# A wrap-padded blur and a scored max pooling on 8 cores: the blur as products over tiles of 29 by 4 pixels, the pair weights summed by TensorE, and 64 pooled columns a half

## The chip, the cores and the metric

The kernel runs on 8 cores of one Trainium2 chip. Each core has its own engines: TensorE (PE, with its weight loads shown as PEld), VectorE (DVE), ScalarE (ACT), GpSimd (POOL) and SyncE (SP, which only issues transfers), and 16 DMA engines. No core waits for another. The metric is the device time of the slowest core in microseconds: a median of 258.75 us over 3 runs of the kernel before (258.1 to 258.77).

## The reference, cut to what matters

The input is x of shape (2, 256, 128, 128) in float32. Two steps are computed:

```python
x = x + L0(_gn(x))      # _gn: mean and variance over each of 32 groups of 8 channels
x = x + L1(_gn(x))

def L0(v):              # a 4 by 4 blur per channel, one kernel for all channels
    v = jnp.pad(v, 3, mode='wrap'); v = jnp.pad(v, (2, 1))      # on height and width
    return conv(v, flip(kernel), VALID)[:, :, 3:h-3, 3:w-3]

def L1(v):
    gap = mean(v, (2, 3))
    score = relu(gap @ w1.T + b1) @ w2.T + b2
    s = relu(score); q = clip(floor(s), 0, 5)      # a number per channel
    pools = [maxpool_same(v, k) for k in (1, 3, 5, 7, 9, 11, 13)]
    return (s - q) * pools[q + 1] + (q + 1 - s) * pools[q] + v
```

A channel's score needs the mean of every channel of the blurred and normalised picture, and those need the variance of the blurred groups. A core therefore also computes statistics of the 24 groups that are not its own.

## The kernel before, in words

A core owns 64 channels of one picture (8 groups). Its 128 partitions are 2 halves of the width by 64 channels; the right half is stored mirrored, so that both count columns from the outer edge to the middle. A tile of it (`own`, `pool_odd`, `pool_even`) has a column of 128 rows after the other. A max pool of window 2r+1 is made out of the one of radius r-1 by one maximum along the columns (`along`, L738, and L741 as well for radius 1) and one along the rows (L753, and L756 for radius 1). As each radius takes one more column across the middle, both halves carry 6 more columns of the other half: radius r is made for 70-r columns. The work goes in chunks of columns, `CUTS = [0, 16, 32, 48, 60]`, and VectorE does it all. `pool_even` lies in the same memory (`shared`) as the input of the blur.

**Loads.** SP issues, in this order (`FIRST_LOADS`): taps, constants, samples, then the own channels as `xt` (5 pieces, columns by rows, for the statistics and the pooling) and as `xc` (5 pieces, rows on the partitions, for the blur) interleaved, regions 0 to 4 of the other groups among them, and 5 parameter tensors.

**Blur.** GpSimd adds columns w and w+3 (L394, "outer") and w+1 and w+2 (L399, "inner"), which is allowed since the taps are symmetric; VectorE tests that symmetry (`mirrored`) and builds the two circulant matrices `circ` (L673, L675). TensorE multiplies each of the 70 columns twice with 128 by 128 matrices (L456, L457) into a ring of 4 PSUM banks of 4 columns. `add_blur` (L716, VectorE) adds a bank, scaled, to `own`. Radius 1 of the pooling follows per chunk. SP writes each finished chunk of radii 1 to 5 to a table in DRAM (L336); radius r may overwrite its buffer once the table of radius r-2 is written.

**Statistics of the other groups.** Per group ScalarE packs a region (L572), TensorE multiplies its patches with their surroundings in 4 column blocks of 32 (L477), ScalarE copies the 98 sums per partition out (L580), GpSimd multiplies them with 3 sets of weights `pair_w` (L423), ScalarE sums these with 3 activations (L585). ScalarE issues the load of region g+5 after the copy of group g. Groups 0 to 5 stand between blur banks (`WOVEN`), the other 18 behind. ScalarE also squares the own channels after the blur (L594).

**Score and output.** After radius 4 VectorE works out the score in steps between pooling instructions (L790 to L853). GpSimd then issues 8 gathers (L439, an indirect DMA each), two for each quarter of the columns, out of the tables, by the channel's q. Gather 0 needs the tables of columns 0 to 15 of radius 5. There are 5 slots for them in the memory of the regions. TensorE sums 40 columns with 4 diagonal matrices (L536), VectorE the last 24 (L894, L899), ScalarE takes the banks out (L641), SP stores.

Of the kernel before, what the change touches and what calls it, by code (L numbers as in the profile page):

```python
# [28 lines left out]
U32 = mybir.dt.uint32  # L29
ALU = mybir.AluOpType  # L30
# [3 lines left out]
P = 128  # L34
# [6 lines left out]
KS = 4  # L41
# [13 lines left out]
COLS = HALF + POOLS  # L55
# [6 lines left out]
XT_CUTS = [0, 16, 32, 48, 64, 70]  # L62
XC_CUTS = [0, 12, 27, 42, 57, 73]
OUTER_CUTS = [0] + [k - (KS - 1) for k in XC_CUTS[1:]]

CUTS = [0, 16, 32, 48, 60]
# [29 lines left out]
PAIRS = 8  # L96
# [4 lines left out]
WOVEN = {5: 1, 8: 1, 11: 1, 14: 1, 16: 1, 17: 1}  # L101
# [6 lines left out]
SUMMED = {g: 0 for g in range(7)} | {g: 2 for g in range(9, 15)}  # L108

INNER_AT = 8  # L110

FIRST_LOADS = ["xt0", "xc0", "xt1", "xc1", "xt2", "xt3", "xc2", "xt4", "xc3", "region0", "xc4", "region1", "region2", "region3", "region4"]
# [22 lines left out]
C_SHIFT = 0  # L135
C_GROUP = C_SHIFT + KS * P
# [5 lines left out]
LCONST = C_ADDR + 1  # L142


def host_constants():
# [4 lines left out]
    shifts = [np.roll(eye, a - BACK, axis=0) for a in range(KS)]  # L150
# [7 lines left out]
    parts = [*shifts, same_group, same_channel, lag_col.reshape(P, -1), lag_row.reshape(P, -1), thresholds, addresses]  # L158
# [3 lines left out]
def build(nc, groups_x, samples, own_t, own_c, taps_in, w1_in, w1_own_in, b1_in, w2_in, b2_in, consts, out):  # L162
    ctx = ExitStack()
    with ctx:
# [13 lines left out]
        row_shift = [cst[:, C_SHIFT + a * P:C_SHIFT + (a + 1) * P] for a in range(KS)]  # L178
# [3 lines left out]
        thresholds, addresses = cst[:, C_THRESH:C_ADDR], cst[:, C_ADDR:LCONST]  # L182
# [12 lines left out]
        circ = sb("circ", [P, KS, P])  # L195
# [14 lines left out]

        own = sb("own", [P, COLS + 1, H])
        pool_odd = sb("pool_odd", [P, COLS + 1, H])
        outer = pool_odd
        shared = sb("shared", [P, XCOLS * P])
        blur_in = shared[:].rearrange("p (k m) -> p k m", m=P)
        pool_even = shared[:, 0:(COLS + 1) * H].rearrange("p (w h) -> p w h", h=H)
# [20 lines left out]
        pairs = [sb(f"pairs{i}", [P, NEAR]) for i in range(PAIRS)]  # L237
        weighted = [sb(f"weighted{i}", [P, 3, NEAR]) for i in range(2)]
        sums = sb("sums", [P, 4, OTHERS])
# [8 lines left out]
        lag_tmp = weighted[0][:].rearrange("p w (r n) -> p w r n", r=NR)  # L248
        mirror_row, mirrored = sb("mirror_row", [P, 2 * KS]), sb("mirrored", [P, 1], U32)
# [18 lines left out]
        circ_ready = sem("circ_ready")  # L268
# [6 lines left out]
        mirror_known, reloaded = sem("mirror_known"), sem("reloaded")  # L275
        outer_ready, inner_ready = sem("outer_ready"), sem("inner_ready")
# [3 lines left out]
        weighted_done, summed = sem("weighted_done"), sem("summed")  # L280
# [7 lines left out]
        FILLS = 9  # L288
# [11 lines left out]
        def _(sp):  # L300
# [12 lines left out]
            sp.dma_start(cst[:], consts).then_inc(consts_in, 16)  # L313
            sp.dma_start(sample, samples).then_inc(sample_in, 16)
            for name in FIRST_LOADS:
                load(name)
# [32 lines left out]
        def _(pool):  # L349
# [19 lines left out]
            nc.gpsimd.memset(lag_cols[:], 0.0).then_inc(fills, 1)  # L369

# [20 lines left out]
            for i in range(len(xc_in)):  # L391
                pool.wait_ge(xc_in[i], 16)
                a, b = OUTER_CUTS[i], OUTER_CUTS[i + 1]
                tt(outer[:, 1 + a:1 + b], blur_in[:, a:b], blur_in[:, a + KS - 1:b + KS - 1], ALU.add).then_inc(outer_ready, 1)  # L394
                if i:

                    pool.wait_ge(outer_ready, i + 1)
                    pool.wait_ge(inner_ready, i)
                    tt(blur_in[:, a:b], blur_in[:, a + 1:b + 1], blur_in[:, a + 2:b + 2], ALU.add).then_inc(inner_ready, 1)  # L399
            pool.wait_ge(inner_ready, len(xc_in))  # L400
# [5 lines left out]
            flat_tmp = weighted[1][:].rearrange("p w n -> p (w n)")[:, 0:3 * KS * NC].rearrange("p (k n) -> p k n", n=NC)  # L406
# [4 lines left out]
            for d in range(KS):  # L411
# [3 lines left out]
                if d:  # L415
                    after(tt(pair_w[:], pair_w[:], lag_tmp, ALU.add))
            flat_pairs = pair_w[:].rearrange("p w r n -> p w (r n)")
            for g in range(OTHERS):

                pool.wait_ge(pairs_out, g + 1)  # L420
                if g >= 2:
                    pool.wait_ge(summed, g - 1)
                tt(weighted[g % 2][:], flat_pairs, pairs[g % PAIRS][:].unsqueeze(1).to_broadcast([P, 3, NEAR]),  # L423
                   ALU.mult).then_inc(weighted_done, 1)

# [17 lines left out]
        def _(pe):  # L443
            def blur(n, paired):

                if n >= CONV_RING:
                    pe.wait_ge(blurred, n - CONV_RING + 1)
                cols = range(n * BANK_COLS, min(COLS, (n + 1) * BANK_COLS))
                for i, (a, b) in enumerate(zip(OUTER_CUTS, OUTER_CUTS[1:])):
                    if paired and cols[0] < b and cols[-1] >= a:  # L450
                        pe.wait_ge(inner_ready, i + 1)
                for w in cols:
                    i = w - cols[0]
                    dst = conv_ps[n % CONV_RING][:, i * H:(i + 1) * H]
                    if paired:
                        nc.tensor.matmul(dst, blur_in[:, w, :], circ[:, 1, :], start=True, stop=False)  # L456
                        mm = nc.tensor.matmul(dst, outer[:, 1 + w, :], circ[:, 0, :], start=False, stop=True)  # L457
                        continue

                    for half in range(2):  # L460
                        mine = slice(half * OWN, (half + 1) * OWN)
                        for j in range(KS):
                            mm = nc.tensor.matmul(dst[mine], blur_in[:, w + j, mine], circ[:, KS - 1 - j if half else j, :],
                                                  start=(j == 0), stop=(j == KS - 1))
                mm.then_inc(conv_done, 1)
# [497 lines left out]
```

## Time and profile before

| What | Value |
| --- | --- |
| median of 3 runs | 258.75 us |
| the profiled execution's own time | 258.1 us |
| its span on the slowest core (core 5) | 256.3 us |
| spans of the 8 cores | 240.9 to 256.3 us |
| PE busy | 131.2 us (51%) |
| DVE busy | 215.5 us (84%) |
| ACT busy | 78.8 us (31%) |
| POOL busy | 164.0 us (64%) |
| DMA | 62.46 MB, mean 244 GB/s |

"Busy" is the time in which an engine had an instruction running, an instruction's waits inside it (for a port, say) included. The span is from the first to the last instruction. 1.8 us of the execution's time lie outside it. An engine can be busy 84% of the time and still leave the end to others: the chain of waits tells what each stage waited for.

### The profile page before, as it was taken

How to read it: one execution, taken by the hardware profiler on the slowest of the kernel's cores; microseconds unless marked ns; L12 is line 12 of the kernel's file. 1: busy time of each engine (PE TensorE's matmuls, PEld its weight loads, DVE VectorE, ACT ScalarE, POOL GpSimd, SP SyncE). 2: the span in 40 equal slices, each digit the busy share in tenths (PEclk: the TensorE clock that was granted, in tenths of full speed). 3: DMA queues.
4: the chain of work that ended last, by engine and by line, in shares of the span. 5: the costliest groups of instructions: out<-in, count | busy, mean ns of one | idle time of the engine just before them, and what ended most of it. 6: DMA issues, size and time to landing. Idle time of an engine off the chain costs nothing.

```text
span 256.3 us, 4674 instructions; the slowest of 8 cores (240.9 to 256.3 us)
## 1 busy us (share of the span) xinstructions
PE 131.2 (51%) x1914; PEld 100.2 (39%) x1914; DVE 215.5 (84%) x189; ACT 78.8 (31%) x266; POOL 164.0 (64%) x120
## 2 busy tenths in 40 slices
PE   0000808990597945475625554522006972039994
PEld 0000808990597935364624443422002430014441
DVE  0944998899999999999999999999999999912540
ACT  2000005114014654986476643452004000001332
POOL 5776899999999994379999624383006099941000
PEclk9999985997599997979795895595555899556999
DMA  5999999433307375999999999975333994199867
GB/s 132 303 328 336 330 333 325 141 120 118 164 3 281 120 269 140 277 258 281 333 317 287 318 322 314 353 287 218 120 164 113 326 283 98 10 341 422 292 256 318
DMA packets 11687, 62.46 MB, mean 244 GB/s; under 512 B 1936, under 2 KB 2064, under 8 KB 7824
## 3 DMA queue, kind: packets, MB, share of 16 engines
q1 hardware_dynamic: 7776, 39.41, 44.8%
q10 hardware_dynamic: 2736, 14.34, 19.1%
q0 software_dynamic: 1152, 8.39, 9.5%
q8 instruction: 17, 0.28, 0.4%
q14 instruction: 6, 0.05, 0.1%
HBM read 36.96 MB, written 25.17 MB: 242 GB/s over the span
## 4 chain that ended last, share of the span: by engine, by line
DVE 42%; issue 22%; DMA 16%; PE 15%; POOL 2%; SPq 1%; ACT 0%; POOLq 0%
DVE along L738 12%; DMA ring<-pool_tables,addr 9%; DVE pool_odd L753 8%; DMA own<-in_own_t 8%; DVE shared L753 6%; DVE along L741 6%; PE conv_ps L536 4%; DVE own L716 4%; PE pair_ps L536 3%; PE conv_ps L456 3%; PE conv_ps L457 2%; DVE pool_odd L756 2%; DVE own_ex L704 2%; POOL ring L439 2%; PE shift_ps L536 1%
## 5 line engine op out<-in xcount | busy, mean ns | idle before, releaser
L423 POOL TENSOR_TENSOR weighted<-pair_w,pairs 128x294 f32<-128x294 f32 x24 | 55.1, 2318 | 26.0 <-ACT pairs L580 16.0
L477 PE MATMUL pair_ps<-ring 128*32 128x98 f32 x1536 | 47.9, 283 | 35.2 <-ACT pairs L580 24.1
L477 PEld LDWEIGHTS pair_ps<-ring 128*32 128x32 f32 x1536 | 42.0, 126 | 40.3 <-ACT ring L572 30.9
L439 POOL DMA_INDIRECT ring<-pool_tables,addr x8 | 25.8, 3228 | 35.5 <-DVE addr L839 17.9
L456 PE MATMUL conv_ps<-circ,shared 128*128 128x128 f32 x140 | 31.3, 310 | 27.0 <-DVE shared L696 13.5
L456 PEld LDWEIGHTS conv_ps<-circ,shared 128*128 128x128 f32 x140 | 24.5, 219 | 28.2 <-DVE own L716 14.1
L738 DVE TENSOR_TENSOR along<-pool_odd 128x2048 f32<-128x2048 f32 (+4 forms) x15 | 33.0, 2219 | 0.1
L572 ACT ACTIVATE ring<-ring,neg_shift 128x1024 f32<-128x1024 f32 x24 | 27.9, 1162 | 15.8 <-DMA ring<-in_groups_x 15.6
L753 DVE TENSOR_TENSOR shared<-along 128x2048 f32<-128x2048 f32 (+4 forms) x15 | 31.8, 2138 | 0.0
L753 DVE TENSOR_TENSOR pool_odd<-along 128x2048 f32<-128x2048 f32 (+4 forms) x15 | 31.4, 2100 | 0.2
L457 PE MATMUL conv_ps<-circ,pool_odd 128*128 128x128 f32 x140 | 30.0, 299 | 0.0
L457 PEld LDWEIGHTS conv_ps<-circ,pool_odd 128*128 128x128 f32 x140 | 24.3, 217 | 0.0
L585 ACT ACTIVATE weighted<-weighted 128x98 f32<-128x98 f32 x72 | 19.7, 275 | 14.5 <-POOL weighted L423 14.2
L738 DVE TENSOR_TENSOR along<-shared 128x2048 f32<-128x2048 f32 (+3 forms) x10 | 21.9, 2194 | 0.0
L394 POOL TENSOR_TENSOR pool_odd<-shared 128x1920 f32<-128x1920 f32 (+2 forms) x5 | 19.9, 3981 | 2.8 <-DMA shared<-in_own_c 2.7
L399 POOL TENSOR_TENSOR shared<-shared 128x1920 f32<-128x1920 f32 (+1 forms) x4 | 19.2, 4810 | 1.6 <-DVE shared L696 1.4
L899 DVE SCALAR_TENSOR_TENSOR own<-ring,col,own 128x1024 f32<-128x1024 f32 x6 | 7.4, 1281 | 14.2 <-DMA ring<-pool_tables,addr 14.2
L641 ACT ACTIVATE own<-conv_ps,own_add 128x512 f32<-128x512 f32 x6 | 4.1, 687 | 45.6 <-PE conv_ps L536 45.6
L580 ACT COPY pairs<-pair_ps 128x98 f32<-128x98 f32 x24 | 5.5, 227 | 37.0 <-PE pair_ps L477 37.0
L741 DVE TENSOR_TENSOR along<-along,own 128x2048 f32<-128x2048 f32 (+2 forms) x5 | 15.3, 3054 | 0.2
L738 DVE TENSOR_TENSOR along<-own 128x2048 f32<-128x2048 f32 (+2 forms) x5 | 14.5, 2901 | 0.2
L585 ACT ACTIVATION_READ_ACCUMULATOR weighted<-weighted 128x1 f32 x72 | 13.5, 188 | 0.0
(146 smaller groups left out, 208.5 us busy)
## 6 DMA issues: line engine op xcount, KB each, us to landing
ring<-in_groups_x ACTq DMA_DIRECT2D x19, 737.0 KB, 10.9
pool_tables<-pool_odd SPq DMA_DIRECT2D x9, 1024.0 KB, 8.6
pool_tables<-shared SPq DMA_DIRECT2D x6, 1024.0 KB, 8.5
own<-in_own_t SPq DMA_DIRECT2D x4, 1024.0 KB, 17.1
ring<-in_groups_x SPq DMA_DIRECT2D x5, 737.0 KB, 29.8
shared<-in_own_c SPq DMA_DIRECT2D x3, 960.0 KB, 24.2
pool_tables<-pool_odd SPq DMA_DIRECT2D x3, 768.0 KB, 12.2
out<-own SPq DMA_DIRECT2D x2, 1024.0 KB, 5.7
```

What stands on the lines that cost most here:

```text
L394: tt(outer[:, 1 + a:1 + b], blur_in[:, a:b], blur_in[:, a + KS - 1:b + KS - 1], ALU.add).then_inc(outer_ready, 1)
L423: tt(weighted[g % 2][:], flat_pairs, pairs[g % PAIRS][:].unsqueeze(1).to_broadcast([P, 3, NEAR]), ALU.mult).then_inc(weighted_done, 1)
L439: pool.indirect_dma_start(gather_slot(n, i), None, tables[n].rearrange("r p w (h a) -> (r p w h) a", a=1), bass.IndirectOffsetOnAxis(addr[ ...
L456: nc.tensor.matmul(dst, blur_in[:, w, :], circ[:, 1, :], start=True, stop=False)
L457: mm = nc.tensor.matmul(dst, outer[:, 1 + w, :], circ[:, 0, :], start=False, stop=True)
L477: mm = nc.tensor.matmul(dst[mine], packed[g % PACKS][:, n * PATCH:(n + 1) * PATCH], region[g % TILES][:, r:r + NR, c:c + NC], start=(turn ...
L536: return nc.tensor.matmul(out_ps[bank_no % len(out_ps)][:], circ[:, term, :], src, start=start, stop=stop)
L572: nc.scalar.activation(dst, src, ACT.Identity, bias=neg_shift[:, g:g + 1], accum_out=sums[:, 3, g:g + 1]).then_inc(pack_done, 1)
L585: ins = nc.scalar.activation(weighted[g % 2][:, s], weighted[g % 2][:, s], ACT.Identity, accum_out=sums[:, s, g:g + 1])
L738: k = stepped(tt(dst, src[:, a:b], src[:, a + 2:b + 2], ALU.max))
L741: k = stepped(tt(dst, dst, src[:, a + 1:b + 1], ALU.max))
L753: ins = tt(dst, src[:, :, 0:H], src[:, :, 2:H + 2], ALU.max)
```

## The change

It does five things.

1. The blur's input is laid out as tiles: 29 rows by 4 columns of pixels (116) on the partitions, 17 tiles across by 5 down, 64 channels by 2 halves behind. A bank of 4 output columns is 5 row tiles by 2 halves by 2 products (its own tile of columns and the next one), with matrices `blur_mat` that the host lays out out of the taps. The sums of L394 and L399, the test of symmetry, the reload branch and `circ` go. `xc` is now 5 pieces of 116 partitions, cut at tiles 0, 2, 5, 9, 13 and 17.
2. SP's order is: taps, constants, all 4 pieces of `xt`, `blur_mat` (116 partitions), samples, then `xc0 xc1 region0 region1 xc2 region2 region3 xc3 region4 xc4`, parameters.
3. Each half pools 64 columns at every radius, in chunks cut at 0, 8, 16, 32, 48, 60. For the last chunk it needs one column of the other half: SP copies it by two DMAs of 64 partitions (`exchange`), once out of `own` and once out of each radius. VectorE waits for it before `along` of the last chunk.
4. The products of pairs are kept for all groups (`pairs`), and TensorE sums them at the end with 98 products of 3 columns in 4 column blocks; VectorE picks the diagonal (`group_sums`) as a first, new step of the score. GpSimd's L423 and ScalarE's L585 go.
5. Seven groups instead of six stand between blur banks, of which there are 16 instead of 18.

```diff
-COLS = HALF + POOLS
+COLS = HALF
-XT_CUTS = [0, 16, 32, 48, 64, 70]
-XC_CUTS = [0, 12, 27, 42, 57, 73]
+XT_CUTS = [0, 16, 32, 48, 64]
+TCOL = BANK_COLS
+TILE_COLS = -(-XCOLS // TCOL)
+ROW_TILES = 5
+OROWS = -(-H // ROW_TILES)
+IROWS = OROWS + KS - 1
+TPIX = IROWS * TCOL
+XC_CUTS = [0, 2, 5, 9, 13, 17]
-CUTS = [0, 16, 32, 48, 60]
+CUTS = [0, 8, 16, 32, 48, 60]
-WOVEN = {5: 1, 8: 1, 11: 1, 14: 1, 16: 1, 17: 1}
+WOVEN = {4: 1, 6: 1, 8: 1, 10: 1, 12: 1, 14: 1, 15: 1}
+FIRST_LOADS = ["xt0", "xt1", "xt2", "xt3"]
+THEN_LOADS = ["xc0", "xc1", "region0", "region1", "xc2", "region2", "region3", "xc3", "region4", "xc4"]
...
+        blur_mat = sb("blur_mat", [TPIX, 2, MAT_COLS])
+        blur_in = shared[0:TPIX].rearrange("p (t r m) -> p t r m", r=ROW_TILES, m=P)
...
+            def exchange(buf):
+                for half in range(2):
+                    mine, other = slice(half * OWN, (half + 1) * OWN), slice((1 - half) * OWN, (2 - half) * OWN)
+                    sp.dma_start(buf[mine, COLS + 1], buf[other, COLS]).then_inc(neighbour_in, 16)
...
+                    if radius == 1 and c == CHUNKS - 1:
+                        sp.wait_ge(blurred, BANKS)
+                        exchange(own)
                     sp.wait_ge(pool_chunk, (radius - 1) * CHUNKS + c + 1)
+                    if c == CHUNKS - 1:
+                        exchange(pool_buf[buf])
...
+                for i, (a, b) in enumerate(zip(XC_CUTS, XC_CUTS[1:])):
+                    if a in (n, n + 1):
+                        pe.wait_ge(xc_in[i], 16)
+                for r in range(ROW_TILES):
+                    a, b = r * OROWS, min((r + 1) * OROWS, H)
+                    for ahead, first in ((0, 0), (1, 1)):
+                        for half in range(2):
+                            mm = nc.tensor.matmul(dst[mine, first:outs, a:b], blur_in[:, n + ahead, r, mine], mat,
+                                                  start=(ahead == 0), stop=(ahead == 1))
...
-            for i in range(len(xc_in)):
-                tt(outer[:, 1 + a:1 + b], blur_in[:, a:b], blur_in[:, a + KS - 1:b + KS - 1], ALU.add)
-                    tt(blur_in[:, a:b], blur_in[:, a + 1:b + 1], blur_in[:, a + 2:b + 2], ALU.add)
-                tt(weighted[g % 2][:], flat_pairs, pairs[g % PAIRS][:].unsqueeze(1).to_broadcast([P, 3, NEAR]),
+            pe.wait_ge(weights_ready, 1)
+            pe.wait_ge(pairs_out, OTHERS)
+            for n in range(NEAR):
+                turn, array = divmod(n, ARRAYS)
+                mm = nc.tensor.matmul(pair_ps[0][array * GROUP_PAD:(array + 1) * GROUP_PAD, 0:3], pairs[:, :, n], flat_pairs[:, :, n],
+                                      start=(turn == 0), stop=(n + ARRAYS >= NEAR))
...
+                if c == CHUNKS - 1:
+                    dve.wait_ge(neighbour_in, 32 * radius)
...
+                dve.wait_ge(weighted, 1)
+                tt(group_sums[:], pair_ps[0][:, 0:3].unsqueeze(2).to_broadcast([P, 3, OTHERS]),
+                   pick_group.unsqueeze(1).to_broadcast([P, 3, OTHERS]), ALU.mult).then_inc(picked, 1)
```

## Rows read from the trace of the kernel before

**Rows 1.** The page, busy time of each engine (share of the span), instructions

```profile
PE 131.2 (51%) x1914; PEld 100.2 (39%) x1914; DVE 215.5 (84%) x189; ACT 78.8 (31%) x266; POOL 164.0 (64%) x120
```

**Rows 2.** The page, the chain that ended last, by engine

```profile
DVE 42%; issue 22%; DMA 16%; PE 15%; POOL 2%; SPq 1%; ACT 0%; POOLq 0%
```

**Rows 3.** DVE's timeline: start us, us, engine, line, operation, tiles; two pooling instructions

```profile
48.07 6.51 DVE L738 TENSOR_TENSOR along<-own 128x2048 f32<-128x2048 f32 x1
...
114.53 2.86 DVE L753 TENSOR_TENSOR shared<-along 128x2048 f32<-128x2048 f32 x1
```

**Rows 4.** POOL's timeline beside them

```profile
52.51 6.47 POOL L399 TENSOR_TENSOR shared<-shared 128x2048 f32<-128x2048 f32 x1
...
113.22 29.46 POOL L423 TENSOR_TENSOR weighted<-pair_w,pairs 128x294 f32<-128x294 f32 x12 [0.77 <-ACT weighted L585]
```

**Rows 5.** DVE's timeline: a blur's additions, radius 1's last chunk, radius 6, its end

```profile
66.10 2.71 DVE L716 SCALAR_TENSOR_TENSOR own<-conv_ps,own_r,own 128x512 f32<-128x512 f32 x4
...
103.34 1.36 DVE L738 TENSOR_TENSOR along<-own 128x1152 f32<-128x1152 f32 x1
104.74 1.36 DVE L741 TENSOR_TENSOR along<-along,own 128x1152 f32<-128x1152 f32 x1
...
203.69 4.48 DVE L738 TENSOR_TENSOR along<-pool_odd 128x2048 f32<-128x2048 f32 x2
208.10 2.28 DVE L753 TENSOR_TENSOR shared<-along 128x2048 f32<-128x2048 f32 x1
...
221.63 3.68 DVE L894 SCALAR_TENSOR_TENSOR own<-shared,col,own 128x1024 f32<-128x1024 f32 x3
```

**Rows 6.** DVE's timeline: where it waited for pieces 1 and 2 of xt

```profile
18.05 2.47 DVE L697 BATCH_NORM_STATS2 bn<-own 128x6 f32<-128x512 f32 x4 [3.38 <-DMA own<-in_own_t]
23.91 2.53 DVE L696 TENSOR_TENSOR shared<-shared 128x1152 f32<-128x1152 f32 x1 [3.39 <-DMA own<-in_own_t]
```

**Rows 7.** The page, DMA queues of SP and ACT: packets, MB, share of 16 engines

```profile
q1 hardware_dynamic: 7776, 39.41, 44.8%
q10 hardware_dynamic: 2736, 14.34, 19.1%
```

**Rows 8.** Windows: from:to, busy time of each engine, then granted clock, DMA share, GB/s

```profile
30.00:36.00 6.00, 2.25 (x20) 2.07 (x18) 5.42 (x7) 0.00 (x0) 5.92 (x3) 1.00 1.00 336
...
246.00:256.00 10.00, 6.47 (x16) 2.53 (x14) 0.97 (x1) 1.70 (x3) 0.00 (x0) 0.96 0.78 315
```

**Rows 9.** The chain in order of time: start us, us; blur products, warm and cold

```profile
31.07 0.22 PE conv_ps L456 x2
...
41.06 0.43 PE conv_ps L456 x2
```

**Rows 10.** PE's timeline: one group's products, and 4 banks of one output term

```profile
48.96 1.59 PE L477 MATMUL pair_ps<-ring 128*32 128x98 f32 x64
...
235.14 3.60 PE L536 MATMUL conv_ps<-shared,circ 128*128 128x512 f32 x8
```

**Rows 11.** DMA issues: KB each, median us from issue to landing, last chunks of odd radii

```profile
pool_tables<-pool_odd SPq DMA_DIRECT2D x3, 256.0 KB, 12.0
```

**Rows 12.** POOL's timeline on core 5, the third gather

```profile
205.62 16.71 POOL L439 DMA_INDIRECT ring<-pool_tables,addr  x1 [8.05 <-DMA pool_tables<-pool_odd]
```

**Rows 13.** POOL's timeline on core 4, the fourth gather

```profile
203.93 1.90 POOL L439 DMA_INDIRECT ring<-pool_tables,addr  x1 [0.31 <-issue]
```

**Rows 14.** The cores view, core 4

```profile
core 4: 241.5 us, clock 0.816
```

**Rows 15.** DVE's timeline around steps of the statistics and of the score

```profile
156.27 0.15 DVE L872 RECIPROCAL own_r<-own_std 128x1 f32<-128x1 f32 x1
...
178.69 2.28 DVE L738 TENSOR_TENSOR along<-shared 128x2048 f32<-128x2048 f32 x1
...
194.47 2.28 DVE L753 TENSOR_TENSOR pool_odd<-along 128x2048 f32<-128x2048 f32 x1
```

More of the change, by code:

```diff
@@ L70, with cut @@
 TABLES = POOLS - 1
-def cut(radius, c):
-    return CUTS[c], CUTS[c + 1] if c + 1 < CHUNKS else COLS - radius
+def cut(c):
+    return CUTS[c], CUTS[c + 1] if c + 1 < CHUNKS else HALF
 LAG = KS - 1
@@ L141 @@
 C_ADDR = C_THRESH + QMAX
-LCONST = C_ADDR + 1
+C_PICK = C_ADDR + 1
+LCONST = C_PICK + OTHERS
 def host_constants():
@@ L236, in build @@
         neg_shift = sb("neg_shift", [P, OTHERS])
-        pairs = [sb(f"pairs{i}", [P, NEAR]) for i in range(PAIRS)]
-        weighted = [sb(f"weighted{i}", [P, 3, NEAR]) for i in range(2)]
-        sums = sb("sums", [P, 4, OTHERS])
+        pairs = sb("pairs", [P, GROUP_PAD, NEAR])
+        setup_tmp = sb("setup_tmp", [P, 3, NEAR])
+        chan_sums = sb("chan_sums", [P, OTHERS])
+        group_sums = sb("group_sums", [P, 3, OTHERS])
         fin = sb("fin", [P, 5, OTHERS])
@@ L313, in _ @@
             sp.dma_start(cst[:], consts).then_inc(consts_in, 16)
+            for name in FIRST_LOADS:
+                load(name)
+            sp.dma_start(blur_mat[:], blur_mats).then_inc(mats_in, 16)
             sp.dma_start(sample, samples).then_inc(sample_in, 16)
-            for name in FIRST_LOADS:
+            for name in THEN_LOADS:
                 load(name)
@@ L369, in _ @@
             nc.gpsimd.memset(lag_cols[:], 0.0).then_inc(fills, 1)
+            nc.gpsimd.memset(pairs[:, OTHERS:GROUP_PAD], 0.0).then_inc(fills, 1)
             nc.gpsimd.memset(lag_w[:], 0.0)
@@ L443, in _, with blur @@
         def _(pe):
-            def blur(n, paired):
+            def blur(n):
                 if n >= CONV_RING:
                     pe.wait_ge(blurred, n - CONV_RING + 1)
[L448 to L464, printed above, removed]
+                for i, (a, b) in enumerate(zip(XC_CUTS, XC_CUTS[1:])):
+                    if a in (n, n + 1):
+                        pe.wait_ge(xc_in[i], 16)
+                outs = min(TCOL, COLS - n * TCOL)
+                dst = conv_ps[n % CONV_RING][:].rearrange("p (w h) -> p w h", h=H)
+                for r in range(ROW_TILES):
+                    a, b = r * OROWS, min((r + 1) * OROWS, H)
+                    for ahead, first in ((0, 0), (1, 1)):
+                        if first >= outs:
+                            continue
+                        for half in range(2):
+                            mine = slice(half * OWN, (half + 1) * OWN)
+                            mats = blur_mat[:, half].rearrange("p (o q) -> p o q", q=OROWS)
+                            mat = mats[:, TCOL:TCOL + outs - 1, 0:b - a] if ahead else mats[:, 0:outs, 0:b - a]
+                            mm = nc.tensor.matmul(dst[mine, first:outs, a:b], blur_in[:, n + ahead, r, mine], mat,
+                                                  start=(ahead == 0), stop=(ahead == 1))
                 mm.then_inc(conv_done, 1)
@@ L618, in _ @@
                     load_region(g + TILES)
-                for _ in range(SUMMED.get(g, 1)):
-                    sum_weighted(next(sums_to_take))
                 for _ in range(SQUARED.get(g, 0)):
@@ L764, in _ @@
             for c in range(CHUNKS):
-                while bank_no * BANK_COLS < cut(1, c)[1] + 1:
+                made_for = cut(c)[1] + 1 if c < CHUNKS - 2 else COLS
+                while bank_no * BANK_COLS < made_for:
                     add_blur(bank_no)
@@ L903, in _, with lay_out_taps @@
                         ins.then_inc(out_ready, 1)
+def lay_out_taps(kernel):
+    flipped = kernel[::-1, ::-1]
+    mats = np.zeros((IROWS, TCOL, 2, 2 * TCOL - 1, OROWS), np.float32)
+    for ahead in range(2):
+        for o in range(ahead, TCOL):
+            for c in range(TCOL):
+                j = c - o + TCOL * ahead
+                for q in range(OROWS):
+                    if 0 <= j < KS:
+                        mats[q:q + KS, c, 0, o + (TCOL - 1) * ahead, q] = flipped[:, j]
+                        mats[q:q + KS, c, 1, o + (TCOL - 1) * ahead, q] = flipped[:, KS - 1 - j]
+    return mats.reshape(TPIX, 2, MAT_COLS)
 def lay_out(x, kernel, w1, b1, w2, b2):
```

175 lines of the change are left out of this document (62 added, 113 removed).

## The prediction

> **What bounds the kernel now.** Read the page first: VectorE is busy 84% of the span and GpSimd 64% [rows 1], and the chain that ended last runs most through VectorE, with much "issue", which here lies mostly between pooling instructions that follow one another [rows 2]. So VectorE's stream of maxima, from its first blur addition to the end of radius 6 at 221.63 us [rows 5], sets when the last gathers can be used, and a tail of 256.3 - 221.6 = 34.7 us follows.
>
> Next, VectorE's timeline beside GpSimd's. The same instruction on 2048 elements takes 6.51 us at 48.07, 2.86 us at 114.53 [rows 3] and 2.28 us in radius 6 (two of them 4.41 us apart, so 2.20 each) [rows 5]. At 48 to 61 us both engines take turns: GpSimd's 6.47 us at 52.51 and VectorE's 6.51 us are each a wait and then the work. At 114 GpSimd runs L423 without a pause, 12 in 29.46 us [rows 4]. In radius 6 GpSimd has no tensor work. What GpSimd does for the blur and the pairs is therefore paid by VectorE.
>
> Then the loads: VectorE waits for xt until 18.05 and 23.91 us [rows 6], with all 16 DMA engines full at 336 GB/s [rows 8].
>
> **The change, part by part.** I lay VectorE's new stream out in absolute time, up to the end of radius 6, T (221.6 before).
>
> *Pooling without GpSimd beside it.* From radius 6 [rows 5]: 17.94 us for 64 columns twice in 10 instructions, so 0.1326 us a column and 0.08 an instruction. With 6 chunks 12 instructions: 18.0 us a radius, 5 radii 90.0 us. Radius 1: its instructions wait for one another, 1.40 us for 9 columns (103.34 to 104.74), so 0.20 an instruction. A chunk of 8 columns is 4 x (1.06 + 0.20) = 5.1 us, of 16 9.3, of 12 7.2, of 4 2.9. A bank's addition is 0.67 us (4 in 2.71, overlapping), 16 banks. Small steps: the score took 194.47 - 178.69 - 4 x 2.20 = 7.0 us between pooling instructions, the steps from 156.27 on seven times 0.17 = 1.2 us [rows 15]; the new step (0.3) with the wait for TensorE's product of it (1.3, estimated by two such short steps and a hand over) and the memset: 10.1 us in all.
>
> *What is computed no more.* The 6 columns of overlap are in these sums. ScalarE's L585 and GpSimd's sums go; ScalarE waited most of the time anyway, so I count nothing for it.
>
> *xt first.* Up to xt1 3.76 MB are issued before, up to xt2 5.79 MB; VectorE got them at 18.05 and 23.91, so 2.9 us a MB. Now xt3 stands at 4.49 MB: 20.2 us. Statistics end at about 23.3. Not on the path, as TensorE's blur comes later.
>
> *The blur's loads.* This is where I choose. All transfers of the trace have 128 partitions. ScalarE's 19 took 2736 packets, SP's 54 took 7776: both 144 each [rows 7], which is 16 x 9: eight rows and a completion on each of 16 engines, whatever the size. So transfers are dealt in equal shares of whole rows. xc and blur_mat have 116 = 4 x 29 rows. Equal whole shares exist on 4 engines at most. Bounds: 16 engines (as every row), or 4. I take 4, since no share in the trace is uneven. The engines' rate is 336/16 = 21.0 GB/s each with reads alone, and 315/(0.78 x 16) = 25.2 in the tail [rows 8]; with 12 of 16 idle nothing else limits the four, so I take 25. Those four carry, after xt3: blur_mat 42 KB, samples 25, xc0 149: 8.6 us, so xc0 at 28.8. xc1 (223 KB) at 37.7. Regions 0 and 1 (47 KB each an engine) and xc2 (297) at 53.4. Regions 2, 3, xc3 and two regions that ScalarE issues after groups 0 and 1: 72.9. Region 4, xc4 and two more: 90.5.
>
> The Trainium skill (page DMA: Bandwidth & Descriptors, section on why a DMA increments its semaphore by 16) says that a transfer runs on the largest number of engines up to 16 that divides its outermost dimension, with 100 partitions on 10; by that rule 116 run on 4. The packet rows agree for 128 and show nothing for other counts.
>
> *The blur's products.* A bank is 20 products of 78 to 104 columns (1792 columns) in two halves of 64. L456's pair of instructions for 128 columns is 0.22 us warm and 0.43 cold [rows 9]. One half after the other that is 3.1 warm, 6.0 cold; side by side 1.5 and 3.0. The 32-column products of L477 do run beside each other: 32 x 98 columns in 1.59 us [rows 10] against 5.4 in a row. I take 1.9 and 3.8; each bank that follows a wait for xc is cold.
>
> *VectorE's stream then.* Bank 2 is there about 45 us, chunk 0 until 50. Bank 4 needs xc2: 57.2, chunk 1 until 63. Bank 8 needs xc3: 76.7, chunk 2 until 86.7. Bank 12 needs xc4: 90.5 + 3.8 = 94.3, + 0.7 + 9.3 = 104.3 for chunk 3. Chunk 4 with three banks: 2.0 + 7.2 = 113.5.
>
> *The neighbour's column, radius 1.* SP issues it behind the table of chunk 4, VectorE needs it at once. The nearest row is a last chunk of a table, issued right behind another: 12.0 us to landing [rows 11]. Bounds 4 and 12, I take 9: 122.5. Chunk 5: 125.4. In radii 2 to 6 the copy has 18.0 - 2.9 = 15.1 us until it is needed, over 12.0: hidden, with 3 us to spare.
>
> T = 125.4 + 90.0 + 10.1 = 225.5, 3.9 us later than before.
>
> *Pair weights.* 196 short instructions; L477 takes 24 ns for each of 64, 0.15 us each is the upper end (half a bank of 0.3): 5 to 29 us. The last regions are issued from about 106 us on, 12 of 0.755 MB at 168 to 336 GB/s, so all are in at 134 to 160. VectorE asks at about 178. Hidden; at both upper ends 11 us would show.
>
> *The gathers.* On core 5 the third gather's issue took 16.71 us [rows 12] and ended 0.7 us after 221.63, the first non-maximum [rows 5]: GpSimd gets no turn in a stream of maxima. Before, gathers 0 and 1 went out during the score steps. Now gather 0 waits for chunks 0 and 1 of radius 5, which land after the score's last step, in the stream. All 8 then go out at T, and TensorE has 8 more banks to do behind it, 2 x 3.55 = 7.1 us [rows 10]. The tail is 41.8.
>
> The Trainium skill (SBUF — State Buffer, two separate sides) holds that GpSimd cannot write descriptors while VectorE holds the shared ports. Core 5 agrees, core 4, below, does not.
>
> Sum: span 225.5 + 41.8 = 267.3, and 1.8 outside it: **269.1 us**, against 258.1 of the profiled execution. The runs' median is 0.3% above that, which I leave.
>
> **Rivals.**
>
> A. *Sixteen engines after all.* Then xc0 lands at 23.6, xc1 at 26.1, xc4 at 47 (2.9 us a MB) and VectorE never waits for them: first additions 32 to 37, radius 1 at 84.6 + 9, T = 93.6 + 90.0 + 10.1 = 193.7. Span 193.7 + 41.8 = 235.5, time **237.3 us**: faster. For it: every trace row has 16 engines. Against: none has 116 rows. It decides at the front alone: below xc4 at about 80 us the whole is faster than before.
>
> B. *Gathers get through.* On core 4 the fourth gather was issued in 1.90 us in the middle of radius 6 [rows 13], and that core's span was 241.5 [rows 14], a tail of 20.9. If that held on all 8 cores: 225.5 + 20.9 + 1.8 = **248 us**. Against: the slowest core counts and six of eight are at 253 to 256.
>
> C. *The neighbour's column late in each radius.* VectorE now writes 4.19 MB of tables in 18 us, 233 GB/s, beside the regions. If the copy lands after 20 us rather than 12, each of 5 radii waits 5 us: **294 us**. Against: the regions are in by 160.
>
> **How the numbers follow.** Four engines, gathers held back, copies hidden: 0.66, own range 256 to 284 (21 GB/s an engine adds 13 us; a short exchange and 27 GB/s take 10). A 0.14, B 0.08, C 0.08, others 0.04. Range 240 to 285: it takes in B and leaves out A's middle and C. Faster by over 0.3% (about what can be told from no change): A, B and the low end of the first, 0.28; within 0.3% 0.03; slower 0.69.
>
> **What would show it.** Four engines: q1's packets about 9300, with 120 and not 132 or so for each transfer of 116 rows; a DMA share near 0.25 to 0.5 between 25 and 85 us; PE waiting for xc2, xc3 and xc4 at about 53, 73 and 90. Pooling: 2.28 us for 2048 elements from the first chunk on, 18 us a radius. The exchange: one wait of 4 to 12 us before the last chunk of radius 1, none later. The pair weights: DVE does not wait for them. The gathers: the first issue ends right after the first L894. The prediction is wrong if the blur's loads all land before 50 us, or if radius 2 to 5 take over 20 us each.

## The result and the profile after

The changed kernel takes 286.38 us (median of 4 runs, 283.1 to 291.2) against 258.43 us for the kernel before on the same chip: a ratio of 1.097, 95% interval 1.089 to 1.105. Two of the four runs fell in a slower state, in which the cores of one die lag, and the other two took 283.1 and 284.7 us (283.9 in the middle); the ratios in this document are of runs outside that state, the medians of all runs. The forecast was 269.1 us with a range of 240 to 285. The sign and the main mechanism were as forecast, the size was not: 11 us slower were forecast and 28 measured, and the median lies 1.4 us outside the range. The profiled execution took 283.14 us, with a span of 281.1 us on core 1. Its page:

```profile
PE 131.6 (47%) x2472; PEld 102.2 (36%) x2472; DVE 170.5 (61%) x182; ACT 59.0 (21%) x122; POOL 55.5 (20%) x88
...
DMA  6995652723847924999994999999213810399988
...
q1 hardware_dynamic: 9312, 39.66, 42.6%
q10 hardware_dynamic: 2736, 14.34, 17.2%
...
DMA 40%; DVE 18%; SPq 17%; PE 16%; issue 7%; ACT 0%; ACTq 0%; POOLq 0%; DVEq 0%
```

VectorE's busy time fell from 215.5 to 170.5 us and GpSimd's from 164.0 to 55.5 [rows 1], and the kernel is slower all the same. The chain says why: it ran 42% through VectorE [rows 2] and now runs 40% through DMA and 17% through SP's own queue. In the DMA row slices 4 to 15 (28 to 112 us) mostly show 2 to 8 tenths.

TensorE's timeline shows when each piece of the blur's input came, as start, duration, and in brackets the wait and what ended it:

```profile
30.53 3.26 PE L461 MATMUL conv_ps<-blur_mat,shared 116*64 116x104 f32 x40 [30.53 <-DMA shared<-in_own_c]
43.52 6.33 PE L461 MATMUL conv_ps<-blur_mat,shared 116*64 116x104 f32 x120 [7.03 <-DMA shared<-in_own_c]
61.41 3.25 PE L461 MATMUL conv_ps<-blur_mat,shared 116*64 116x104 f32 x40 [11.56 <-DMA shared<-in_own_c]
81.38 3.25 PE L461 MATMUL conv_ps<-blur_mat,shared 116*64 116x104 f32 x40 [7.60 <-DMA shared<-in_own_c]
98.87 3.26 PE L461 MATMUL conv_ps<-blur_mat,shared 116*64 116x104 f32 x40 [2.64 <-DMA shared<-in_own_c]
```

Five pieces, five waits. The windows of the same stretch (from:to, busy times, granted clock, DMA share, GB/s) stood at 1.00 and 336 GB/s before [rows 8]:

```profile
24.00:30.00 6.00, 0.00 (x0) 0.00 (x0) 0.00 (x0) 0.00 (x0) 4.86 (x7) 1.00 0.28 97
...
42.00:48.00 6.00, 4.49 (x77) 4.49 (x79) 0.75 (x1) 1.25 (x2) 0.00 (x0) 1.00 0.27 102
48.00:60.00 12.00, 1.84 (x48) 1.69 (x44) 6.31 (x6) 1.27 (x2) 0.00 (x0) 0.72 0.53 139
```

A share of 0.27 is little over four engines of sixteen. SP's own timeline shows the queue filling up behind them: an instruction of SP that issues a transfer lasted 0.39 us at the start and lasts up to 9.33 us here.

```profile
34.42 5.47 SPq L311 DMA_DIRECT2D shared<-in_own_c  x1
39.93 9.33 SPq L316 DMA_DIRECT2D ring<-in_groups_x  x1
49.30 4.15 SPq L311 DMA_DIRECT2D shared<-in_own_c  x1
...
121.77 1.55 SPq L336 DMA_DIRECT2D own<-own  x2
```

The last piece was issued only at 49.30 us and came at 98.87. VectorE's timeline gives the rest of the path, up to T, the end of radius 6 (221.63 before [rows 5]):

```profile
136.10 0.69 DVE L700 TENSOR_TENSOR along<-own 128x512 f32<-128x512 f32 x1 [14.73 <-DMA own<-own]
...
139.15 2.36 DVE L700 TENSOR_TENSOR along<-pool_odd 128x1024 f32<-128x1024 f32 x2
...
157.05 0.17 DVE L836 TENSOR_REDUCE own_sq_sum<-small_ps 128x1 f32<-128x16 f32 x1
...
195.85 0.23 DVE L753 TENSOR_TENSOR group_sums<-pair_ps,cst 128x72 f32<-128x72 f32 x1 [2.23 <-PE pair_ps L517]
...
240.44 2.48 DVE L861 SCALAR_TENSOR_TENSOR own<-shared,col,own 128x1024 f32<-128x1024 f32 x2
```

A wait of 14.73 us for the neighbour's column, which SP had asked for at 121.77; radius 2 in 17.9 us (139.15 to 157.05); 2.23 us for the pair weights. The first gather on GpSimd, and the one behind it:

```profile
215.80 25.57 POOL L438 DMA_INDIRECT ring<-pool_tables,addr  x1 [186.46 <-DMA pool_tables<-pool_odd]
241.64 0.94 POOL L438 DMA_INDIRECT ring<-pool_tables,addr  x1 [0.27 <-issue]
```

It was issued 24.6 us before T and ended 0.9 us behind it, with the first instruction that is no maximum. The tail is 281.1 - 240.4 = 40.7 us.

### The profile page after: what moved, and what is told of

It reads as the page before. It is cut to its first block, busy times and chain, and to the rows that moved or that the text cites. A ratio compares the mean times of both kernels' runs of the same rounds, so it can differ in the third digit from the quotient of the medians.

```text
span 281.1 us, 5573 instructions; the slowest of 8 cores (272.4 to 281.1 us)
## 1 busy us (share of the span) xinstructions
PE 131.6 (47%) x2472; PEld 102.2 (36%) x2472; DVE 170.5 (61%) x182; ACT 59.0 (21%) x122; POOL 55.5 (20%) x88
## 3 DMA queue, kind: packets, MB, share of 16 engines
q1 hardware_dynamic: 9312, 39.66, 42.6%
q0 software_dynamic: 1152, 8.39, 8.9%
## 4 chain that ended last, share of the span: by engine, by line
DMA 40%; DVE 18%; SPq 17%; PE 16%; issue 7%; ACT 0%; ACTq 0%; POOLq 0%; DVEq 0%
DMA shared<-in_own_c 18%; DMA ring<-pool_tables,addr 11%; SPq L316 10%; PE conv_ps L533 7%; DVE along L700 7%; SPq L311 6%; DMA ring<-in_groups_x 5%; DMA own<-own 5%; DVE pool_odd L715 3%; DVE shared L715 2%; PE pair_ps L475 2%; PE pair_ps L533 2%; DVE along L703 2%; PE pair_ps L517 1%; DMA pool_tables<-pool_odd 1%
## 5 line engine op out<-in xcount | busy, mean ns | idle before, releaser
L461 PE MATMUL conv_ps<-blur_mat,shared 116*64 116x104 f32 (+3 forms) x640 | 35.0, 278 | 61.3 <-DMA shared<-in_own_c 59.4
L475 PEld LDWEIGHTS pair_ps<-ring 128*32 128x32 f32 x1536 | 44.6, 133 | 41.2 <-ACT ring L569 21.7
L461 PEld LDWEIGHTS conv_ps<-blur_mat,shared 116*64 116x64 f32 x640 | 33.1, 165 | 63.1 <-issue 55.8
L676 DVE SCALAR_TENSOR_TENSOR own<-conv_ps,own_r,own 128x512 f32<-128x512 f32 x16 | 11.6, 747 | 37.7 <-PE conv_ps L461 37.7
L715 DVE TENSOR_TENSOR pool_odd<-along 128x1024 f32<-128x1024 f32 (+3 forms) x18 | 28.2, 1574 | 0.2
L715 DVE TENSOR_TENSOR shared<-along 128x1024 f32<-128x1024 f32 (+3 forms) x18 | 28.1, 1573 | 0.0
L700 DVE TENSOR_TENSOR along<-pool_odd 128x1024 f32<-128x1024 f32 (+3 forms) x18 | 28.1, 1573 | 0.1
L533 PE MATMUL conv_ps<-ring,diag 128*128 128x512 f32 x24 | 12.5, 675 | 29.8 <-DMA ring<-pool_tables,addr 29.8
L700 DVE TENSOR_TENSOR along<-shared 128x1024 f32<-128x1024 f32 (+3 forms) x12 | 18.8, 1572 | 0.0
L655 DVE BATCH_NORM_STATS2 bn<-own 128x6 f32<-128x512 f32 x16 | 9.9, 681 | 7.6 <-DMA own<-in_own_t 7.6
L582 ACT ACTIVATE shift_ps<-own,own_neg 128x512 f32<-128x512 f32 x16 | 11.1, 693 | 2.3 <-issue 1.3
```

What stands on the lines that cost most here:

```text
L461: mm = nc.tensor.matmul(dst[mine, first:outs, a:b], blur_in[:, n + ahead, r, mine], mat, start=(ahead == 0), stop=(ahead == 1))
L475: mm = nc.tensor.matmul(dst[mine], packed[g % PACKS][:, n * PATCH:(n + 1) * PATCH], region[g % TILES][:, r:r + NR, c:c + NC], start=(turn ...
L533: return nc.tensor.matmul(out_ps[bank_no % len(out_ps)][:], diag[:, term, :], src, start=start, stop=stop)
L582: nc.scalar.activation(squares, own[:, 1 + n * SQ:1 + (n + 1) * SQ], ACT.Square, bias=own_neg[:], accum_out=own_sq[:, n:n + 1]).then_inc(s ...
L676: stt(mine, conv_ps[n % CONV_RING][:, 0:(b - a) * H].rearrange("p (w h) -> p w h", h=H), own_r[:], mine, ALU.mult, ALU.add).then_inc(blurr ...
L700: k = stepped(tt(dst, src[:, a:b], src[:, a + 2:b + 2], ALU.max))
```

## The experiments

The theory held three parts: the loads of 116 rows run over 4 engines and cost some 30 us; the neighbour's column is late because it stands behind table writes; the gathers are shut out by the stream of maxima.

**1. The blur's loads on 128 rows.** `own_c` and `blur_mats` are padded with 12 rows that nothing multiplies.

```diff
-  sp.dma_start(blur_in[:, a:b], own_c[:, a:b])            # 116 rows
+  sp.dma_start(blur_rows_in[:, a:b], own_c[:, a:b])       # 128 rows
```

> The changed kernel with one edit: the blur's input and its matrices are stored with 128 rows instead of 116 (12 rows of padding that no product reads), so their 6 loads have 128 partitions. Theory (the 116 rows ran on 4 engines, and that alone set the front): 144 packets for each of the six, the last piece of xc lands near 50 us instead of 98.7, VectorE no longer waits for banks, radius 1 ends near 99, all else as in the changed kernel (101.5 us from there to the end of radius 6, tail 40.7): about 243 us. Rival (the front is slow for another reason: the tile products on a cold TensorE, or xc behind xt): banks still come 8 to 10 us apart, 265 us or more.

Measured: 252.13 us, ratio to before 0.963 (0.951 to 0.975), though it moves more bytes. Its page, a window, and SP's, VectorE's and GpSimd's timelines:

```profile
q1 hardware_dynamic: 9456, 40.20, 45.4%
...
24.00:36.00 12.00, 1.00 0.98 331
...
88.18 1.49 SPq L338 DMA_DIRECT2D own<-own  x2
...
100.76 0.69 DVE L702 TENSOR_TENSOR along<-own 128x512 f32<-128x512 f32 x1 [12.97 <-DMA own<-own]
...
202.79 3.73 DVE L863 SCALAR_TENSOR_TENSOR own<-shared,col,own 128x1024 f32<-128x1024 f32 x3
...
178.14 25.57 POOL L440 DMA_INDIRECT ring<-pool_tables,addr  x1 [146.38 <-DMA pool_tables<-pool_odd]
```

The six loads each have 144 packets now where they had 120 (9456 - 9312 = 6 x 24), and the engines are full. The loads cost 286.4 - 252.1 = 34 us. Without them the rest of the change makes the kernel faster, by 3.7%. It also shows the two late waits undiminished: 12.97 us for the neighbour, 25.57 us for a gather. It is 9 us above the 243 expected. On the slowest core (span 249.0 us) T came at 202.79 us, 2.3 later than expected, and the tail was 46.2 us instead of 40.7, for which no cause was found; the other seven cores have spans of 238.9 to 245.3 us.

**2. The same bytes, cut as 112 and 4 rows.** No padding; each load of `own_c` becomes two.

```diff
-  sp.dma_start(blur_in[:, a:b], own_c[:, a:b])
+  sp.dma_start(blur_in[0:112, a:b], own_c[0:112, a:b])
+  sp.dma_start(blur_in[112:TPIX, a:b], own_c[112:TPIX, a:b])
```

> The changed kernel with each of the five loads of own_c cut into 112 rows and 4 rows, the same bytes, no padding. Theory: the transfer of 116 rows went over 4 engines alone because 116 divides by 4 and not by 8 or 16; 112 divides by 16, so the bulk goes over 16 engines at once and the kernel takes about the time of the padded one: 250 to 258. In the packets of SyncE's queue: 112+16 and 4+4 in place of 116+4 for each of five loads. Rival: not the count of rows but the layout (rows of 116 of 4.6 KB and more, more transfers in SyncE's queue) is what is slow: 275 to 290.

Measured: 254.95 us, ratio to before 0.985 (0.978 to 0.993). The page, the window, the neighbour:

```profile
q1 hardware_dynamic: 9392, 39.66, 49.8%
...
24.00:36.00 12.00, 1.00 1.02 253
...
109.17 0.69 DVE L701 TENSOR_TENSOR along<-own 128x512 f32<-128x512 f32 x1 [14.14 <-DMA own<-own]
```

The packets are 9312 - 5 x 120 + 5 x (112 + 16 + 4 + 4) = 9392, exactly. Two transfers in place of one, the same 39.66 MB, and 283.9 - 255.0 = 29 us are back. So it is the number of rows and neither their layout nor their bytes. The bulk on 16 engines moves only 253 GB/s here against 331 with 128 rows; why, this run does not tell.

**3. The kernel before, its loads of `own_c` cut as 116 and 12 rows.** This puts the suspected cost alone into the old kernel.

> The kernel before with one edit: each load of xc is issued as two, of 116 and of 12 partitions, same bytes. If 116 rows run on 4 engines: the DMA share falls to about a quarter between 35 and 60 us, the last piece of xc lands near 65 us instead of 40, xt waits behind it on those four engines by some 5 us, and the whole is 5 to 15 us slower. If they were dealt over 16 engines: the same time as before within 1 us.

Measured: 290.14 us, ratio 1.120 (1.105 to 1.134): 32 us slower where 5 to 15 were expected. A window, and VectorE's and SP's timelines:

```profile
36.00:48.00 12.00, 1.00 0.31 103
...
30.19 2.47 DVE L698 BATCH_NORM_STATS2 bn<-own 128x6 f32<-128x512 f32 x4 [14.20 <-DMA own<-in_own_t]
...
45.57 3.02 DVE L697 TENSOR_TENSOR shared<-shared 128x1152 f32<-128x1152 f32 x1 [12.90 <-DMA own<-in_own_t]
...
4.63 0.51 SPq L309 DMA_DIRECT2D own<-in_own_t  x1
...
15.67 14.05 SPq L306 DMA_DIRECT2D shared<-in_own_c  x1
```

The expectation had priced only the blur's input. But VectorE waited 14.20 and 12.90 us for pieces 1 and 2 of `xt`, where it had waited 3.38 and 3.39 [rows 6]. Piece 1 goes over 16 engines and was issued at 4.63 us, behind the first pieces of 116 and 12 rows. It came at 30.19, 25.6 us later; in the kernel before it took 15.0 us (3.06 to 18.05). So a transfer on few engines also delays the transfers over all 16 that stand behind it in its queue, probably in the share of them that those few carry. SP was later stuck for 14.05 us at the issue of a small piece, but both pieces that VectorE waited for had been issued before that.

**4. The neighbour's column of radius 1 asked for ahead of chunk 4's table**, on top of experiment 1.

```diff
-                    if radius == 1 and c == CHUNKS - 1:
+                    if radius == 1 and c == CHUNKS - 2:
```

> e1 and one more edit: SP issues the neighbour's column out of own before the table of chunk 4, as soon as all banks are added, 7 us earlier. Theory (the 14.7 us were the copy's issue behind the table plus a queue of transfers on the same engines): VectorE waits 7 to 8 us less, the time falls by as much. Rival (the wait is set by the regions' loads on the other queue): the wait stays over 10 us.

Measured: 246.86 us, ratio 0.949 (0.939 to 0.960), against 0.963 for experiment 1: some 3.6 us less where 7 to 8 were expected. SP's and VectorE's timelines:

```profile
80.35 1.78 SPq L338 DMA_DIRECT2D own<-own  x2
...
91.29 0.69 DVE L702 TENSOR_TENSOR along<-own 128x512 f32<-128x512 f32 x1 [3.80 <-DMA own<-own]
...
134.80 0.69 DVE L702 TENSOR_TENSOR along<-shared 128x512 f32<-128x512 f32 x1 [7.37 <-DMA shared<-shared]
```

The wait fell from 12.97 to 3.80 us. But the column still came 10.9 us after it was asked for, against 12.6 in experiment 1 (over the eight cores 9.9 against 12.8 on average). It was asked for at 80.35 us instead of 88.18, and that is most of the gain; having no table of chunk 4 ahead of it is worth 3 us at most. And 7.37 us came back in radius 3, where in experiment 1 there was no such wait; probably the tables now meet the regions' loads there. T moved only from 202.79 to 200.79.

**5. Two pauses for GpSimd**, on top of experiment 4: GpSimd counts each gather that it has issued, and VectorE waits for 2 ahead of radius 6 and for 4 after three of its chunks.

```diff
+                    nc.gpsimd.memset(mark[:, k:k + 1], 0.0).then_inc(issued, 1)
...
+                if radius == POOLS:
+                    dve.wait_ge(issued, 2)
...
+                    if radius == POOLS and c == 2:
+                        dve.wait_ge(issued, 4)
```

> e3 and one more edit: VectorE waits before radius 6 until GpSimd has issued gathers 0 and 1, and after chunk 2 of radius 6 until gathers 2 and 3 are issued. Theory (GpSimd gets no turn in the stream of maxima, any pause lets it in): the issue of gather 0 ends in the first pause instead of 25 us later, VectorE loses 3 to 8 us in the pauses, the tail after radius 6 shrinks from 41 to 21 to 28 us, the whole is 7 to 14 us faster than e3. Rival (the tail is bound by the gathers' transfers and TensorE's 8 banks in any case): within 3 us of e3.

Measured: 232.63 us, ratio 0.899 (0.890 to 0.909). GpSimd's and VectorE's timelines:

```profile
179.46 7.58 POOL L442 DMA_INDIRECT ring<-pool_tables,addr  x1 [149.85 <-DMA pool_tables<-pool_odd]
187.34 0.94 POOL L442 DMA_INDIRECT ring<-pool_tables,addr  x1 [0.19 <-issue]
188.58 1.88 POOL L442 DMA_INDIRECT ring<-pool_tables,addr  x1 [0.19 <-issue]
...
188.43 2.36 DVE L705 TENSOR_TENSOR along<-pool_odd 128x1024 f32<-128x1024 f32 x2 [2.42 <-POOL mark L444]
...
206.51 3.68 DVE L870 SCALAR_TENSOR_TENSOR own<-shared,col,own 128x1024 f32<-128x1024 f32 x3
```

The span is 230.3 us, so the tail is 23.8 us. One pause of 2.42 us brought the ratio from 0.949 to 0.899, some 13 us. The third gather went out in 1.88 us although VectorE was back in its maxima, and two more right behind it as well; the second pause was never needed.

**6. Chunk 4's table held back behind the neighbour's column in every radius**, on top of experiment 5.

```diff
+                    if c == CHUNKS - 2:
+                        continue
                     sp.wait_ge(pool_chunk, (radius - 1) * CHUNKS + c + 1)
                     if c == CHUNKS - 1:
                         exchange(pool_buf[buf])
+                    for t in ((c - 1, c) if c == CHUNKS - 1 else (c,)):
```

> The e4 kernel, but the write of chunk 4's table is held by SyncE until chunk 5 is pooled and the neighbour's column of that radius has been asked for. Theory: the small copy from half to half lands late because it queues behind table writes of 0.5 MB on the same 16 engines; with the last write ahead of it some 3 us older, the wait of 7.4 us in radius 3 falls under 2 us and the kernel takes 224 to 230 us against 232.6. Rival: the copy is late for another reason (loads of the groups' regions in the same stretch), so nothing changes: 231 to 234; or the delayed table writes hold the first gather and cost it back: 233 to 238.

Measured: 226.27 us, ratio 0.876 (0.869 to 0.883), the fastest version of this case. VectorE's and SP's timelines and a window:

```profile
132.24 0.69 DVE L709 TENSOR_TENSOR along<-shared 128x512 f32<-128x512 f32 x1 [5.66 <-DMA shared<-shared]
...
97.02 11.93 SPq L359 DMA_DIRECT2D pool_tables<-shared  x4
111.50 1.09 SPq L340 DMA_DIRECT2D shared<-shared  x2
...
108.00:120.00 12.00, 0.90 1.04 326
```

The copy asked for at 111.50 us had the tables of chunks 0 to 3 of its radius ahead of it, but no longer that of chunk 4, and on this core it still came 20.7 us later; the wait was 5.66 us, not under 2. The slowest core alone misleads here. Over the eight cores the wait in radius 3 was 2.2 to 8.7 us in experiment 5, 5.7 on average, and 0 to 5.7 us in this one, 2.7 on average. That is 3 of the 4.4 us by which T came earlier on average. So holding the table back helps, as the theory had it, but it is not the whole delay. The 16 engines are full in this stretch (a share of 1.04), and from 85 to 140 us the regions' queue took 58.3% of their time and SP's 38.7%. How much of the rest is due to the regions and how much to the other tables stays open.

**7. The two pauses alone, in the kernel before.**

> The kernel before, with only the two pauses of VectorE (a count raised by GpSimd after each gather; VectorE waits for 2 ahead of radius 6 and for 4 after three of its chunks). Theory: the tail of before is long because the gathers behind the first get no descriptors out while VectorE's stream of maxima runs (16.7 us in one gather), whatever the change. Then one pause of 5 to 8 us lets them in and the tail falls from 35 to about 22: 258 becomes 243 to 250. Rival: the pauses only helped because the changed kernel had more slack there (its GpSimd was free early): 256 to 262 here.

Measured: 254.87 us, ratio 0.985 (0.979 to 0.992), less than expected. The cores differ. GpSimd's timeline of core 3 (span 253.5 us) and of core 0 (240.8 us), third gather:

```profile
203.87 15.06 POOL L441 DMA_INDIRECT ring<-pool_tables,addr  x1 [6.72 <-DMA pool_tables<-pool_odd]
...
201.60 1.40 POOL L441 DMA_INDIRECT ring<-pool_tables,addr  x1 [4.75 <-DMA pool_tables<-pool_odd]
```

On five cores the third gather was shut out for 12.6 to 16.2 us and the spans were 250.0 to 253.5; on three it took 1.4 to 1.6 and they were 240.1 to 240.8. The first pause asked for two gathers, which were long out, and the second came at 218 us.

**8. One pause in the right place, in the kernel before.** VectorE waits for three gathers after the first chunk of radius 6.

```diff
+                    if radius == POOLS and c == 0:
+                        dve.wait_ge(issued, 3)
```

> The kernel before, with one pause of VectorE instead of the two of e5: after the first chunk of radius 6 it waits until GpSimd has got three gathers out. Theory: a gather is shut out when the run of maxima starts before it does, and every pause lets in what stands ahead of it. In e5 the first pause (two gathers) came before the third gather was even issued, and the second (at 218 us) came after 12 to 16 us of being shut out on five cores of eight, whose spans were 250 to 253 us against 240 to 241 on the three where the third gather got through by itself. A pause at 207 to 210 us then lets the third in at once on all eight, at a cost of 1 to 3 us: all spans 239 to 247, the time 243 to 249 us. Rival: the five cores are slow for another reason (the table write that their third gather waits for lands 3 to 5 us later there), and the third gather's 15 us is only where it shows: then spans stay at 250 to 253 and the time at 254 to 257.

Measured: 250.66 us, ratio 0.971 (0.959 to 0.984); spans of the profiled execution 243.1 to 246.6 on all eight cores. Core 5, GpSimd and VectorE:

```profile
202.96 7.38 POOL L441 DMA_INDIRECT ring<-pool_tables,addr  x1 [6.12 <-DMA pool_tables<-pool_odd]
...
210.49 2.29 DVE L741 TENSOR_TENSOR along<-pool_odd 128x2048 f32<-128x2048 f32 x1 [0.95 <-POOL mark L443]
```

A pause of 0.95 us let the gather out. The table write that it waits for still landed at different times on different cores (202.96 here, 207.69 on core 1), and the spans closed up nevertheless: the rival falls. The median is 1.7 us above the expected 249.

**9. The kernel before without the weighting of the pair sums** (GpSimd's 24 products and ScalarE's sums of them are left out).

> The kernel before without GpSimd's twelve weighted products and ScalarE's sums of them (the sums of pairs are set to a constant; what is left out is the weighting of the pair sums, the channels' scores are then of no meaning). Theory: GpSimd's products beside VectorE's maxima made each 2.86 us instead of 2.28 in radii 2 to 4, and nothing else on the path hangs on them: 0.58 us on some 24 maxima, so 244 to 250 us. Rival: VectorE's gain there is taken back, because the score or the neighbour's column comes later than the stream then needs it, or the first gather starves longer: 254 to 259.

Measured: 252.22 us, ratio 0.977 (0.971 to 0.984). VectorE's timeline:

```profile
116.89 2.28 DVE L732 TENSOR_TENSOR shared<-along 128x2048 f32<-128x2048 f32 x1
...
175.74 0.28 DVE L769 COPY fin<-small_ps 128x120 f32<-128x120 f32 x1 [8.39 <-PE small_ps L516]
...
216.50 3.68 DVE L873 SCALAR_TENSOR_TENSOR own<-shared,col,own 128x1024 f32<-128x1024 f32 x3
```

On core 6, the second gather:

```profile
187.16 26.84 POOL L431 DMA_INDIRECT ring<-pool_tables,addr  x1 [0.30 <-issue]
```

The maximum takes 2.28 us where it took 2.86 [rows 3]: GpSimd's work is paid by VectorE, as read from the trace. But VectorE then reached the score 8.39 us before the pairs were done, and T fell by only 221.6 - 216.5 = 5.1 us. So moving the pair weights off GpSimd is worth some 6 us by itself, and on this core it is bounded by the regions' loads, for which ScalarE waited up to 5.48 us each. The gathers bound it too: on core 2, where the third gather got through in 1.02 us, the span was 232.8 us, and on the other seven, each with one gather held for 15.1 to 26.8 us, it was 241.9 to 249.7.

## Why the prediction was wrong in size

Step by step, in the order of its sum:

- *xt first:* VectorE started on the last piece at 19.11 us, against 20.2.
- *Four engines:* right. It wrote about 9300 packets with 120 for a load; the page has 9312 = 53 x 144 + 12 x 80 + 6 x 120 (12 copies of the neighbour's column over 64 partitions). The Trainium skill (DMA: Bandwidth & Descriptors, section on why a DMA increments its semaphore by 16) has it that a transfer runs over the largest number of engines up to 16 that divides its outermost dimension. By that rule 112 rows run on 16 engines and 116 on 4, and experiment 2 agrees: 9392 packets and 29 us back.
- *The loads' arrival:* **this term failed.** The pieces came at 30.5, 43.5, 61.4, 81.4 and 98.9 us, not at 28.8, 37.7, 53.4, 72.9 and 90.5. The prediction took 25 GB/s an engine from a row of the tail and said that nothing else limits the four. It reckoned 61.7 us from the first piece to the last, so 1.54 MB an engine; that took 68.3, so 22.6 GB/s. Two windows with few transfers besides show 97 / (0.28 x 16) = 21.7 and 102 / (0.27 x 16) = 23.6. The row with reads alone, 21.0 [rows 8], was the nearer one: 6.6 us. The first piece came 1.7 us late. Together 8.4 us.
- *The blur's products:* 3.25 us for a bank after a wait (3.8 taken). The bound "one half after the other", 6.0, is excluded. Chunk 4 ended at 136.10 - 14.73 = 121.4, against 113.5.
- *The neighbour's column:* **the second term that failed.** 14.73 us, 9 taken, and above the upper bound of 12. That bound came from a table write [rows 11]; experiments 1 and 2 measured 12.97 and 14.14 as well. What was mis-sized is the time from asking to landing: 14.3 us here. Experiment 4 shows that the table ahead of the copy is only a small part of it: asked for ahead of the table the copy still took 9.9 us on average, against 12.8. The 16 engines are nearly full at that time (a share of 0.98 from 120 to 132 us in the changed kernel), which may be the rest of it; no run shows it alone. It cost 5.7 us.
- *Radii 2 to 6 and the score:* 100.1 us reckoned, 240.44 - 138.95 = 101.5 measured. The 0.1326 us a column is a slip, since 17.94 us less ten times 0.08, over 128 columns, gives 0.1339; by it five radii are 90.5 us instead of 90.0. The pair weights were not wholly hidden (2.23 us): the last region came at 179.6 us and not at 134 to 160. ScalarE had stood still for VectorE's step at 157.05 and issued no regions meanwhile:

```profile
157.25 0.29 ACT L611 ACTIVATE own_std<-own_sq_sum,eps 128x1 f32<-128x1 f32 x1 [18.06 <-DVE own_sq_sum L836]
```

- *The gathers, the tail:* as written; 25.57 us in the first issue, 40.7 us of tail against 41.8. The Trainium skill (SBUF — State Buffer, two separate sides) says that GpSimd cannot write descriptors while VectorE holds the shared ports in one of its two-port modes; an instruction with two inputs in SBUF, as these maxima are, holds them by that section only against a GpSimd operation that reads SBUF. Experiments 5 and 8 agree with a lock in that a pause of 2.42 and 0.95 us ends the wait; they don't agree in that the gathers right behind go out in 1.9 us within the same maxima. By the measurement it is mostly a gather after a longer idle time of GpSimd that is shut out, but not always: the second gather on core 6 of experiment 9 and on core 3 of experiment 3, issued 0.3 us behind the first, took 26.84 and 26.68 us. What lets a gather through stays open.

The sum: 7.9 at chunk 4's end (8.4 for the loads, 0.5 gained behind them), + 5.7 + 1.4 - 1.1 = 13.9 us, on a span reckoned at 267.3 and measured at 281.1. The time outside the span was 2.0, 1.8 taken. The remaining 3.2 us are between the profiled execution and the median of the four; the prediction left its own difference of 0.3% out, and here it was 1.1%.

The rivals: A (16 engines) did not happen, but experiment 1 made it happen and it took 252 us, not 237.3: T was 202.8 against 193.7, of which 4.0 is again the neighbour, and the tail 46.2. B (gathers get through) needs the pauses. C (the copy late in each radius) did not happen in the changed kernel, but in radius 3 alone in experiments 4 to 6: 7.37, 7.49 and 5.66 us on the slowest cores, not five times 5.

The range was too narrow above: it took in 21 GB/s or a late neighbour, not both, and both sit on the same queue.

## What to carry to other kernels

Look at the partition count of each load before anything else: 112 or 128 rows use all engines, 116 used four, and 12 rows of padding or one more cut bought 29 to 34 us of 286. What is put on few engines also delays the transfers over all 16 that are issued behind it. And where a gather's issue has to begin inside a dense stream of maxima, one pause, placed right behind the point where it is ready, is worth more than the microsecond or two that it costs.

## What the runs showed of the hardware

- An indirect gather of GpSimd that starts in VectorE's stream of two-input fp32 maxima, after a long idle time, is held until the stream breaks. In the changed kernel and experiments 1, 2 and 4 that is the first gather on all 32 cores, 25.1 to 25.6 us. A gather issued within 0.3 us behind another mostly took 1.9 to 3.0 us in the same stream, but 26.84 us on one core of experiment 9 and 26.68 on one of experiment 3. In between it goes either way: in the kernel before, third gathers after 5.41 and 5.52 us of idle time took 1.60 and 1.49 us, those after 5.69 to 8.63 us took 16.1 to 19.1, and in experiment 9 one got through after 5.99. That is why the spans of the kernel before fall in two groups, about 241 and 253 to 256 us. What decides was not found.
- An engine of the four moved 21.7 and 23.6 GB/s in two windows while twelve were nearly idle, and 22.6 over 68 us, against 21.0 for each of 16 with reads alone [rows 8]: twelve idle neighbours made the four at most 12% faster.
- A copy of 32 KB within SBUF came 10.2 to 14.3 us after it was asked for behind a table write of 768 KB (16 cores of the changed kernel and experiment 1), and 8.3 to 11.9 us after it without that write right ahead of it (8 cores of experiment 4). At 111.50 us in experiment 6, with all 16 engines full, it took 20.7 us.
